# A two-layer AdaLN kernel: the turn of the scan reordered, token gathers three tiles ahead, code scales spread by TensorE, more expert weights loaded ahead

## What was changed

In the scan, TensorE's turn begins with the decay rows of the next tile, ahead of the transposes of the normalised rows; the logits come behind the state products, the diagonal products ahead of the output projection. VectorE and ScalarE are reordered to match. In the expert stage the scales arrive as 8 rows on 8 partitions, and one matmul with a spreading matrix puts them into bank 5, from which VectorE reads them; the hidden rows of all groups then use bank 4. VectorE decodes one whole block behind each of the first 11 groups. Six more pairs of experts are loaded into the place of the later decoded weights, once all logits are there, so that 19 of 32 pairs are asked for ahead of the groups. In the attention stage the gather of tile 2 is issued inside the turn of tile 0, and behind it each turn issues the gather of the tile three ahead.

```diff
         PAIR = 4 * KC * FI + 2 * DM
-        slot_at = [X0 + PAIR * (i + 1) if i < 3 else A0 + PAIR * (i - 3) if i < 6 else X0 if i == 6 else A0 + PAIR * (i - 4) for i in range(NS)]
+        NE = 6
+        slot_at = [B0 + 4096 + PAIR * i for i in range(NE)] + [A0 + PAIR * (i + 3) for i in range(6)] + [
+            X0 + PAIR * i for i in range(4)] + [A0 + PAIR * i for i in range(3)]
+
+        def slot_of(q):
+
+            return q if q < NE else NE + (q - NE) % NS
+
+        def loads_of(q):
+
+            return 64 if q < NE else 32 * ((q - NE) // NS + 1)
+
+        def loaded_of(q):
+
+            return w_loaded[q // 2 if q < NE else NE // 2 + (q - NE) % NS]
+
...
-        sc = [at(D0 + 1024 + 512 * i, QC) for i in range(2)]
+        sc = [at(D0 + 1024 + 512 * i, QC, parts=8) for i in range(2)]
+        spread = at(small + 800, P, parts=8)
         nib = [[at(D0 + 2048 + 256 * (3 * b + i), QC // 2) for i in range(3)] for b in range(2)]
         NQ = 3 * MLP // QC
-        NEARLY, PACE = 1, 1.5
+        NEARLY = 1
...
-                i = q % NS
-                if q >= NS:
+                i = slot_of(q)
+                if q >= NE + NS:
                     sp.wait_ge(down_mm, (q - NS) // 2 + 1)
-                sp.dma_start(wgu_s[i].rearrange("p a b -> p (a b)"), wgu[q]).then_inc(w_loaded[i], 16)
-                sp.dma_start(wd_s[i].rearrange("p a b -> p (a b)"), wd[q]).then_inc(w_loaded[i], 16)
+                sp.dma_start(wgu_s[i].rearrange("p a b -> p (a b)"), wgu[q]).then_inc(loaded_of(q), 16)
+                sp.dma_start(wd_s[i].rearrange("p a b -> p (a b)"), wd[q]).then_inc(loaded_of(q), 16)
...
-                    sp.dma_start(sc[i], scales[:, c * QC:(c + 1) * QC].unsqueeze(1).to_broadcast([8, 16, QC])).then_inc(pk_loaded[i], 16)
+                    sp.dma_start(sc[i], scales[:, c * QC:(c + 1) * QC]).then_inc(pk_loaded[i], 16)
...
+            for q, tile, early in ((12, 1, True), (13, 2, True), (14, 2, True), (15, 3, True), (11, 3, True), (16, 4, True), (17, 1, False),
+                                   (18, 2, False), (6, 4, False), (7, 5, False), (8, 6, False), (9, 7, False)):
                 sp.wait_ge(st_mm if early else yT_mm, tile)
                 load_pair(q)
             sp.wait_ge(yT_mm, T)
-            load_pair(11)
-            for n in range(NEARLY):
-                load_codes(n)
-            n = NEARLY
+            load_codes(0)
+            load_pair(10)
+            sp.wait_ge(logits_mm, T)
+            for q in range(NE):
+                load_pair(q)
+            load_codes(1)
             for g in range(NG):
-                while n < NQ and 2 * (n - 2) < 2 * NEARLY + g * PACE:
-                    load_codes(n)
-                    n += 1
-                for q in (2 * g + NS - 1, 2 * g + NS):
-                    if NS <= q < E // 2:
+                if g + 2 < NQ:
+                    load_codes(g + 2)
+                for q in (2 * g + NS, 2 * g + NS + 1):
+                    if NE + NS <= q < E // 2:
                         load_pair(q)
...
+            pool.tensor_copy(spread.rearrange("p (a b) -> p a b", b=16), over(ident[0:8, 0:8], 16)).then_inc(pool_consts, 1)
...
+                if t == 0:
+                    gather(2)
                 pool.wait_ge(qn_ready, t + 1)
                 pool.tensor_tensor(tmp[:, :, 64:96], qk[:, :, 0:32], under(rope_s[:, t, 32:64], NH + 1), ALU.mult).then_inc(rope_pool, 1)
-                if t + 2 < T:
-                    gather(t + 2)
+                if t + 3 < T:
+                    gather(t + 3)
...
-                if 0 <= s - 1 < T:
-                    t = s - 1
-                    act.wait_ge(yT_mm, t + 1)
-                    if t >= 2:
-                        act.wait_ge(o_mm, t - 1)
-                    act.activation(yT[:, t % 2, :], bank[6][:, :], ACT.Copy).then_inc(yT_ready, 1)
...
+                if 0 <= s - 1 < T:
+                    t = s - 1
+                    act.wait_ge(yT_mm, t + 1)
+                    if t >= 2:
+                        act.wait_ge(o_mm, t - 1)
+                    act.activation(yT[:, t % 2, :], bank[6][:, :], ACT.Copy).then_inc(yT_ready, 1)
...
                     act.wait_ge(down_mm, g - 1)
-                act.activation(hidT[g % 2], bank[4 + g % 2][0:FI, 0:2 * P], ACT.Copy).then_inc(hidT_ready, 1)
...
             for s in range(T + 2):
-                if 0 <= s - 2:
-                    less_maximum(s - 2)
                 if s < T - 1:
                     state_after(s)
                 if 0 <= s - 2:
-                    choose(s - 2)
+                    less_maximum(s - 2)
                 if s + 1 < T:
                     make_M(s + 1)
-
-                if 0 <= s - 1 < T:
-                    t = s - 1
-                    dve.wait_ge(o_mm, t + 1)
-                    dve.wait_ge(xh_ready, t + 1)
-                    dve.tensor_tensor(x[:, t, :], x[:, t, :], bank[7][:, 0:DM], ALU.add).then_inc(x1_ready, 1)
-                    dve.wait_ge(x1_ready, t + 1)
-                    moments(x[:, t, :], t, mv[2]).then_inc(var_ready, 1)
+                if 0 <= s - 2:
+                    choose(s - 2)
 
                 if s < T:
                     dve.wait_ge(Yd_mm, s + 1)
...
                 if 0 <= s - 1 < T:
                     t = s - 1
+                    dve.wait_ge(o_mm, t + 1)
+                    dve.wait_ge(xh_ready, t + 1)
+                    dve.tensor_tensor(x[:, t, :], x[:, t, :], bank[7][:, 0:DM], ALU.add).then_inc(x1_ready, 1)
+                    dve.wait_ge(x1_ready, t + 1)
+                    moments(x[:, t, :], t, mv[2]).then_inc(var_ready, 1)
+                if 0 <= s - 2:
+                    place_rows(s - 2)
+                if 0 <= s - 1 < T:
+                    t = s - 1
                     dve.wait_ge(rstd_ready, 1 + T + t + 1)
                     normed(h[:, t, :], x[:, t, :], t, mv[2], rstd[2]).then_inc(h2_ready, 1)
-                if 0 <= s - 2:
-                    place_rows(s - 2)
 
...
+                dve.wait_ge(scale_mm, n + 1)
...
-                    last = dve.scalar_tensor_tensor(dst, ff, 16384.0, sc[b], ALU.mult, ALU.mult)
+                    last = dve.scalar_tensor_tensor(dst, ff, 16384.0, bank[5][:, :], ALU.mult, ALU.mult)
...
-            late = 2 * NEARLY
             for g in range(NG):
                 dve.wait_ge(sg_ready, g + 1)
                 if g >= 2:
                     dve.wait_ge(hidT_mm, g - 1)
                 up = bank[2 + g % 2][:, 0:4 * FI].rearrange("p (i a f) -> p i a f", i=2, a=2)[:, :, 1, :]
                 dve.tensor_tensor(hid[g % 2], sg[g % 2], up, ALU.mult).then_inc(hid_ready, 1)
-                while late < 2 * NQ and late < 2 * NEARLY + (g + 1) * PACE:
-                    decode(late // 2, late % 2)
-                    late += 1
+                if g + NEARLY < NQ:
+                    if g == 3:
+                        dve.wait_ge(down_mm, 3)
+                    decode(g + NEARLY, 0)
+                    decode(g + NEARLY, 1)
...
             for s in range(T + 2):
+                if s + 1 < T:
+                    cs_rows(s + 1)
...
                 if s + 1 < T:
-                    cs_rows(s + 1)
                     pe.wait_ge(M_ready, s + 1)
                     mm(bank[2][:, 0:P], bT[:, s + 1, :], cT[:, s + 1, :]).then_inc(G_mm, 1)
-                if 0 <= s - 2:
-                    t = s - 2
-                    if t == 0:
-                        pe.wait_ge(ld_gate, 16)
-                    pe.wait_ge(rowsT_ready, 2 * T + 2 * t + 2)
-                    for j in range(KC):
-                        ins = mm(bank[6][:, 2 * P:2 * P + E], h2T[t % 2][:, j, :], gate_s[:, j, :], start=j == 0, stop=j == KC - 1)
-                    ins.then_inc(logits_mm, 1)
...
+                if 0 <= s - 2:
+                    t = s - 2
+                    if t == 0:
+                        pe.wait_ge(ld_gate, 16)
+                    pe.wait_ge(rowsT_ready, 2 * T + 2 * t + 2)
+                    for j in range(KC):
+                        ins = mm(bank[6][:, 2 * P:2 * P + E], h2T[t % 2][:, j, :], gate_s[:, j, :], start=j == 0, stop=j == KC - 1)
+                    ins.then_inc(logits_mm, 1)
+                if s < T:
+                    if s >= 1:
+                        pe.wait_ge(y_ready, s)
+                    pe.wait_ge(xD_ready, s + 1)
+                    mm(bank[3][:, :], ident, xD[s], start=True, stop=False, skip_group_check=True)
                 if 0 <= s - 1 < T:
                     t = s - 1
                     pe.wait_ge(y_ready, t + 1)
@@ -1226,8 +1253,11 @@
                         ins = pe.transpose(bank[6][:, j * P:(j + 1) * P], zs[:, t, j * P:(j + 1) * P], ident)
                     ins.then_inc(yT_mm, 1)
                 if s < T:
-                    pe.wait_ge(xD_ready, s + 1)
-                    mm(bank[3][:, :], ident, xD[s], start=True, stop=False, skip_group_check=True)
+                    pe.wait_ge(M_ready, s + 1)
+                    for i in range(H):
```

(65 more changed lines are left out.)

## The computation

```python
# 1024 tokens x 256; all float32
x = x + ga * ssd_scan(adaln(x))            # Mamba-like scan: in_proj, decays, chunked states, gate, out_proj
x = x + gb * moe(adaln(x))                 # 64 experts, top 8, at most 64 rows an expert
x = x + ga * window_attention(adaln(x))    # 16 heads x 128, window 64, sinks, rope
x = x + gb * mlp_fp4(adaln(x))             # 256 -> 2048 -> 256, weights in 4-bit codes
# moe
probs = softmax(x @ gate_w.T); w, sel = top_k(probs, 8); w = w / sum(w)
inp = rows of x placed by (expert, slot)                       # (64, 64, 256)
out = einsum(silu(inp @ wg) * (inp @ wu), wd)
y[tok] += out[expert, slot] * w                                # eight rows gathered for each token
# mlp_fp4
vals = NVFP4_LUT[codes].reshape(N, K // 32, 32) * scales[:, :, None]   # one scale for 32 weights
```

## Baseline

| | us |
|---|---|
| median of 3 runs | 826.54 (826.38 to 827.92) |
| profiled execution, its own time | 826.62 |
| its span in the trace | 824.5 |
| PE busy | 609.4 (74%) |
| VectorE (DVE) busy | 465.3 (56%) |
| ScalarE (ACT) busy | 292.0 (35%) |
| GpSimd (POOL) busy | 264.3 (32%) |

### Profiler output for the unedited kernel

How to read it: one execution, slowest core, us unless ns; L and a number is a source line. 1 busy time by engine, 2 the same in 40 slices (tenths; PEclk the granted TensorE clock), 3 DMA queues, 4 the chain that set the end, 5 groups by cost and what they waited for, 6 DMA issues and landing times.

```text
span 824.5 us, 9077 instructions
## 1 busy us (share of the span) xinstructions
PE 609.4 (74%) x3028; PEld 445.8 (54%) x3028; DVE 465.3 (56%) x973; ACT 292.0 (35%) x911; POOL 264.3 (32%) x305
## 2 busy tenths in 40 slices
PE   2996989771555867546679494949498799998996
PEld 1554767650433536324357272726275678887885
DVE  6546464638842550566474848484768446755444
ACT  2644444421332333233544444435356531111110
POOL 1219045577321214542515151515101035540000
PEclk8899998965696778767779696969699999999999
DMA  8500253330499966210103040403000000000000
GB/s 320 215 1 0 87 177 125 124 100 20 139 290 288 289 204 226 71 32 19 50 3 52 0 52 1 49 3 44 9 0 1 1 0 1 1 1 27 1 1 25
DMA packets 26734, 62.80 MB, mean 76 GB/s; under 512 B 5827, under 2 KB 9201, under 8 KB 26112
## 3 DMA queue, kind: packets, MB, share of 16 engines
q1 hardware_dynamic: 17984, 41.23, 15.8%
q0 software_dynamic: 8704, 21.00, 10.1%
HBM read 48.56 MB, written 17.83 MB: 81 GB/s over the span
## 4 chain that ended last, share of the span: by engine, by line
PE 41%; DVE 16%; issue 16%; DMA 11%; POOL 8%; ACT 6%; SPq 2%; POOLq 0%; DVEq 0%; ACTq 0%
PE bank L1097 38%; POOL arena L412 4%; DMA arena<-in_usc 4%; DMA arena<-expert_out,arena 4%; DVE arena L953 3%; ACT arena L610 2%; POOL arena L425 2%; DMA arena<-in_dsc 2%; POOL expert_in L385 1%; DVE arena L995 1%; ACT arena L653 1%; DMA expert_out<-arena 1%; PE bank L1326 1%; DVE arena L787 1%; DMA arena<-in_x 1%
## 5 line engine op out<-in xcount | busy, mean ns | idle before, releaser
L1097 PE MATMUL bank<-arena 128*128 128x128 f32 (+9 forms) x1784 | 403.9, 412 | 86.7 <-ACT arena L653 53.4
L1097 PEld LDWEIGHTS bank<-arena 128*128 128x128 f32 (+4 forms) x1784 | 264.0, 197 | 184.6 <-issue 129.2
L385 POOL DMA_INDIRECT expert_in<-arena x64 | 64.2, 1003 | 61.2 <-DVE arena L849 43.8
L412 POOL DMA_INDIRECT arena<-expert_out,arena x64 | 72.8, 1137 | 18.8 <-issue 18.2
L708 ACT ACTIVATE arena<-bank 128x512 f32<-128x512 f32 x32 | 19.1, 598 | 114.0 <-PE bank L1097 114.0
L425 POOL TENSOR_TENSOR arena<-arena 128x1024 f32<-128x1024 f32 x8 | 18.7, 2342 | 120.7 <-ACT arena L653 120.7
L1078 DVE TENSOR_TENSOR arena<-arena,bank 128x512 f32<-128x512 f32 x32 | 22.0, 687 | 57.7 <-ACT arena L708 57.7
L951 DVE TENSOR_SCALAR arena<-arena 128x256 f32<-128x256 f32 x8 | 2.8, 353 | 90.4 <-DMA arena<-expert_out,arena 90.4
L1097 PE MATMUL bank<-h_hi,gu_hi 128*128 128x512 f32 x128 | 51.5, 402 | 0.5 <-ACT arena L711 0.5
L450 ACT ACTIVATE arena<-arena 128x1 f32<-128x1 f32 (+3 forms) x42 | 12.7, 302 | 109.5 <-DVE arena L968 66.7
L1097 PE MATMUL bank<-h_low,gu_hi 128*128 128x512 f32 x128 | 51.0, 398 | 0.0
(11 more groups left out here) (198 smaller groups left out, 1026.0 us busy)
## 6 DMA issues: line engine op xcount, KB each, us to landing
arena<-in_wgu SPq DMA_DIRECT2D x32, 384.0 KB, 6.0
arena<-in_wd SPq DMA_DIRECT2D x32, 192.0 KB, 11.8
expert_in<-arena SPq DMA_DIRECT2D x1, 4096.0 KB, 23.9
arena<-expert_in POOLq DMA_DIRECT2D x16, 256.0 KB, 8.0
expert_out<-arena POOLq DMA_DIRECT2D x16, 256.0 KB, 7.3
arena<-in_w SPq DMA_DIRECT2D x1, 2048.0 KB, 8.7
arena<-in_wmod SPq DMA_DIRECT2D x1, 1536.0 KB, 15.0
arena<-in_w_in SPq DMA_DIRECT2D x1, 1288.0 KB, 8.5
```

The source lines that it names most:

```text
L385: pool.indirect_dma_start(xin, bass.IndirectOffsetOnAxis(scatter8[:, t, k:k + 1], 0), h[:, t, :], None, bounds_check=SLOTS - 1, oob_is_err ...
L412: pool.indirect_dma_start(gath[t % 2][:, k, :], None, yex, bass.IndirectOffsetOnAxis(gather8[:, t, k:k + 1], 0), bounds_check=SLOTS - 1, o ...
L1097: return pe.matmul(o, lhsT, rhs, start=start, stop=stop, **kw)
```

## Measured

Run time stayed within half a per cent, down by 0.34%.

The changed kernel takes 824.58 us against 826.63 for the kernel before, medians of 29 runs each; the ratio is 0.9966 (95% interval 0.995 to 0.9983). So it is faster by 0.34%, 2 us, where 783 us were forecast; for most ends the two kernels take the same time, an outcome to which the forecast had given a chance of 0.02.

The account below looks back on a forecast made before the run. Three stages, each taken as bound by a loop between engines, were summed: 826.5 - 58 (attention) - 13 (scan) + 25 (experts) = 780 us, put at 783 for new waits, range 760 to 808.

Parts of the forecast that it names:

- Attention: Attention stage: gathers three tiles ahead cut a tile from 42.2 to about 31 us; five tiles and the opening, 58 us gained.
- Scan: Scan: other products ahead of TensorE's waits save 1.6 of 2.4 us idle a turn over eight turns, 13 us gained.
- Expert stage: Expert groups: decode and products wait in a loop, 9.9 us for 11 groups, 4.6 for five; 132 against 107, loss 25 us.
- the start: Opening of the expert stage, which the forecast said its 132 us included; no separate size given.
- the slow case: Expert loop at TensorE's lower clock, code loads exposed, 15 us a group; attention gains only 25 us: about 843 us, chance 0.04 slower.

## Review

### Why the forecast missed: two stages gained as forecast, one lost far more

**The main cause.** The change gains 72 us in the scan and the attention and loses 68 us in the expert stage; by the medians 2 us are left. That the kernel did not end slower is luck, the difference of two large amounts of which one was not foreseen. The loss is one of order, not of work: in the expert stage the spreading matmul, which puts a block's scales on all partitions, stands at the head of TensorE's group and waits for VectorE's decode of the block before; the gate product stands behind it, VectorE's next decode stands behind that group's product, so decode and products take turns where they had overlapped. In addition the codes of the next block are asked for behind weight loads that wait for a down product. Moving the spreading matmul behind the down product and the codes ahead of the weights, with the same instructions and bytes, took the kernel from 824.6 to 735.2 us. With the expert stage of before and the rest of the change it took 755.5.

**Attention: 58 us forecast, 57.6 measured.** The forecast took 31 us for a tile, from a tile of 42.2 us with 11.4 us of waiting for gathered rows. A tile took 31.3 us, and the wait for gathered rows appears only at the opening of the stage. Five tiles went from 206.0 to 154.6 us and the opening gained 5.9, where 52.5 and 6 were forecast. This step held.

**Scan: 13 us forecast, 14 measured, in part by luck.** The forecast put the whole gain into TensorE's idle time, 2.4 us a turn falling to 0.8. Over seven turns the idle time fell from 15.0 to 7.2 us, about 8 us. The other 6 us came from TensorE's busy time, 71.5 to 65.4 us for nearly the same matmuls, at a granted clock of 0.95 where it was 0.88; the forecast had no such term.

**Expert stage: a loss of 25 us forecast, 68 measured. This step failed.** The loop itself was seen: 9.9 us a group was put down, and the first groups took 10.4. What was left out of the sum is the load of the codes. The forecast named exposed code loads only as the way to a slower kernel, at 15 us a group, and counted none. The trace after has six groups of about 16 us, each 5 to 6.5 us longer than the loop: 96 us from the stage's fifth spreading matmul to its eleventh, where six loops of 10.4 us are 62. Putting the codes ahead of the weights on the queue's list gave back 32.8 us.

The 34 us between 96 and 62 are most of the 43 that the forecast loss lacked. Some 8 more are the base: the forecast set its groups, 132 us, against the 107 us of the window from 211 to 318 us, but from the first expert rows to the last down product the kernel before took 98.6 us. The sum also holds no term for the start, though it says so: 11 groups of 9.9 us and five of 4.6 are the 132 already. And the 843 us of the slow case does not come out of its own terms: 11 groups of 15 us and five of 4.6 are 188 us, a loss of 81, which with 25 us gained in attention and 13 in the scan gives about 870.

The late loads could be read from the lists: the DMA queue's list holds, in this order, the weights that wait for the down product of group g-1, and the codes of block g+2. The down product of group g-1 is TensorE's last instruction in step g; the matmul that wants block g+2 is its first in step g+1. So the load had one decode's time, less the four weight loads ahead of it, to land: in one late group it was asked for at 270.58 us, the decode ended at 272.55, it landed at 278.7. The Trainium skill states, in "DMA: Bandwidth & Descriptors", "Anatomy of one DMA — SWDGE (gpsimd) path", that a wait on a semaphore happens on the issuing sequencer, before dispatch. The trace agrees for SyncE's queue too: the code load leaves right behind the weights, 1.8 us after the first of them, and the first leaves when the down product ends. The DMA share around that group, 262 to 280 us in 40 slices of 0.45 us, each digit the busy tenths of a slice, shows that there had been room:

```profile
DMA  0000000000000000086999456999999931110000
```

The queues stood empty until 269.7 us and then carried weights, expert rows and codes together until about 277.

**What the loop cost.** With the codes already ahead of the weights, moving the spreading matmul alone took the kernel from 791.8 to 735.2 us: 56.6 us. With the loop open the smaller scales and the earlier weights show as a gain: the stage takes 80.2 us, against 99.3 with broadcast scales and 13 pairs ahead. With the loop closed the queues were 0.20 to 0.39 busy and the stage took 166.7.

Left open: whether the late codes wait more for the down product or for the weight bytes ahead of them, as the edit moved both; what the smaller scales and the six earlier weight pairs give each by themselves; and how much of the loop's cost is TensorE's lower clock.

### What to carry to other kernels

A helper instruction put on an in-order engine takes its wait along: everything behind it now waits for that too, so place it behind the work that doesn't need it. When a loop is priced, walk round it through every list, the DMA queue's as well, and put each load's time from issue to need beside its time from issue to landing; a load behind another that waits is as late as that one. An exposure that one names as the rival is to be counted out from the lists before it is left out of the sum.

### What the runs showed of the hardware

The loop also slowed TensorE's own work. At the granted clock of 0.60 to 0.68 in the expert stage of the changed kernel, the spreading matmul, a pair of records, took 2.04 to 2.07 us in ten of its eleven places; with the spreading matmul behind the down product and the codes ahead of the weights, at 0.86, it was 1.12 us in the groups looked at, and 13.2 us in all against 21.7 (11 pairs each). TensorE had stood idle for 3 to 10 us before the slow ones; one behind a like wait of 3.9 us still took 1.09 us. The forecast had put 1.1 us. The Trainium skill ("TensorE: Matmul & The Clock Gate", "What's actually happening") tells of just two rates, 1.2 and 2.4 GHz, set by how busy the engine has been; durations of 2.04 and 1.09 us agree with them.
